# Keys times values of the first attention, computed per head pair: four matmuls of 32 stationary by 33 moving columns in place of one of 128 by 129

## The chip, the cores and the metric

The kernel runs on the 8 cores of one Trainium2 chip, every core with its own 4 of the 32 batch elements; nothing is exchanged between cores. The metric is the device time of the slowest core in microseconds. Before the change the median of three runs is 284.47 us (283.88 to 286.68).

## The reference, cut to what matters

Each batch element is 128 rows of 1024 numbers. Two layers follow each other, each an attention and a feed-forward part, every part added to x through a tanh gate. Only the first attention is changed:

```
qh = softmax over the 16 channels of a head,   of layernorm(x)
kh = softmax over the 1024 positions,          of ctx
kvs = einsum('bnhd,bnhe->bhde', kh, ctx per head)      # 8 heads of 16 x 16
out = einsum('bnhd,bhde->bnhe', qh, kvs)
```

The products of keys and values that are needed are thus 8 blocks of 16 by 16 on the diagonal of a 128 by 128 matrix. The softmax over positions needs the sum of the exponentials for each key channel; it comes out of the same matmul, from a column of ones beside the values.

The rest, in order: a low-rank mixture of experts (64 experts of rank 8, 16 chosen); a local attention of 8 heads with a window of 16 positions; a feed-forward part with quantised rows (gate, up, down).

## The kernel before, in words

Each engine has a program written out by hand, in a fixed order, and semaphores tie the programs together. The four batch elements (0 to 3) are staggered: the first two go through the first layer side by side, then the first layer of element a+2 is threaded between the second-layer parts of element a. The order of the calls in each engine's list (L810 to L1010 for TensorE) is thus the order of the work.

For the first attention of element a:

- `load_ctxT` (L284): SyncE loads ctx, transposed to positions on the partitions, 8 chunks of 128 positions, into a tile whose chunks are 129 columns wide. The 129th column is the column of ones, filled once by GpSimd (L332). One load is 128 partitions times 8 pieces of 512 bytes. `ctxT_own` serves elements 0, 2 and 3, and a part of the tile `pT0` serves element 1. All loads of SyncE are issued in one list; the loads of element 3 wait until `keys_values(2)` is done.
- `max_k`, `spread_max` (L1050, L640) give the maximum of each key channel, negated and spread over the partitions; `shift_k` (VectorE, L1060) adds it to all chunks, and `exp_k` (ScalarE, L438) takes the exponential into `key_buf`.
- `keys_values` (TensorE, L649): per chunk one float32 matmul, 128 key columns stationary, 129 columns moving, accumulated over the 8 chunks in bank 3. A float32 matmul runs as two weight loads and two matmul records, so it is 16 and 16 records.
- `scale_kvs` (VectorE, L1075): the reciprocal of column 128, then one operation that multiplies by it and by a mask `kv_mask` that holds tanh(gate) on the eight 16 by 16 blocks and zero elsewhere.
- `out0` (TensorE, L659) multiplies with the queries' exponentials, 16 records of 136 columns, and `norm_out0` (VectorE, L1084) divides by the denominators.

The tile calls `scores` (L732) and `attend` (L752) of the second attention work on 32 by 32 tiles on the array's diagonal; one group of `attend` is 64 matmuls, 128 records. `keys_values(2)` stands between the groups `attend(0, 0)` and `attend(0, 1)`; `keys_values(3)` stands between `attend(1, 0)` and `attend(1, 1)`, which `turn_whole(0, 1)` (8 records, L786) and `out0(3)` follow. At the start the order is `spread_max(0)`, `router_keys()` (which waits for the small load of the router's tables, L632), `keys_values(0)`, `spread_max(1)`, `out0(0)`, `keys_values(1)`, `out0(1)`. VectorE's order there is: copy of the router keys and `prepare`, `norm0_bias(0)`, `scale_kvs(0)`, `shift_k(1)`, `norm0_stats(1)`, `norm0_bias(1)`, `scale_kvs(1)`, `norm_out0(0)`.

## Time and profile before

| | |
|---|---|
| median of three runs | 284.47 us |
| profiled execution, slowest core (4), its own time and span | 293.2 us |
| same execution, spans of cores 0 to 3, 6, 7 | 274.8 to 283.8 us |
| granted TensorE clock, cores 4 and 5 | 0.816, 0.813 |
| granted TensorE clock, the other six | 0.897 to 0.909 |
| TensorE busy, core 2 | 218.9 us (77% of 283.8) |
| VectorE busy, core 2 | 190.3 us (67%) |
| ScalarE, GpSimd busy, core 2 | 77.3 us, 51.8 us |

In the profiled execution cores 4 and 5 were granted a lower TensorE clock than the others; the slowest of the six others is core 2 with 283.8 us. Its rows are read below. In the table, busy is the time in which at least one instruction of the engine ran. "issue" in a row means that the engine stood idle with nothing in the profile that it waited for.

### The profile page before, as it was taken

What the parts mean: (1) busy time and instruction counts of PE and PEld (TensorE: products, weight loads), DVE (VectorE), ACT (ScalarE), POOL (GpSimd) and SP (SyncE); (2) the same over time, 40 slices, a digit from 0 to 9 for tenths busy, and PEclk for the clock granted to TensorE, in tenths of its full rate; (3) what the DMA queues carried; (4) which work ended last, traced back from release to release, by engine and by line L of the source; (5) the groups of instructions that cost most, each with busy time, mean ns of one, the idle gap of its engine ahead of it and who ended that gap; (6) DMA issues with size and microseconds to landing.
All of it is one profiled execution on the core that took longest, in us unless ns stands there. A gap on an engine that the chain in (4) does not pass through costs nothing.

```text
span 293.2 us, 10378 instructions; the slowest of 8 cores (274.8 to 293.2 us)
## 1 busy us (share of the span) xinstructions
PE 237.0 (81%) x4776; PEld 144.1 (49%) x4776; DVE 190.4 (65%) x373; ACT 77.3 (26%) x102; POOL 51.8 (18%) x63
## 2 busy tenths in 40 slices
PE   0497699998789968998999999999895569481844
PEld 0497384443345764654547756464564554330311
DVE  1567942106327768294977589579379977678993
ACT  1131330002321412401146124121731320232530
POOL 1000300000002200024121020240012332508002
PEclk9999988888868876888888888899996557776895
DMA  6999489800920040000000000000000020000003
GB/s 169 280 332 326 126 122 148 160 0 12 361 96 4 4 148 2 0 6 2 2 2 6 2 2 2 4 4 0 4 4 4 4 76 2 4 2 37 36 0 143
DMA packets 7835, 19.38 MB, mean 66 GB/s; under 512 B 608, under 2 KB 4832, under 8 KB 7024
## 3 DMA queue, kind: packets, MB, share of 16 engines
q1 hardware_dynamic: 7360, 15.58, 16.6%
q0 software_dynamic: 432, 3.15, 6.8%
q8 instruction: 37, 0.61, 0.9%
q14 instruction: 6, 0.05, 0.1%
HBM read 19.77 MB, written 2.10 MB: 75 GB/s over the span
## 4 chain that ended last, share of the span: by engine, by line
PE 66%; DVE 16%; issue 10%; ACT 3%; DMA 3%; SPq 1%; POOL 1%; DVEq 0%
PE half_a L699 9%; PE half_a L715 6%; PE half_b L623 6%; PE half_a L623 5%; PE half_b L768 5%; PE half_b L747 5%; PE half_b L699 3%; PE half_b L715 3%; DMA probs<-in_router 3%; PE half_a L667 2%; PE half_a L747 2%; DVE st L1021 2%; PE half_a L691 2%; PE half_b L797 2%; PE half_a L768 2%
## 5 line engine op out<-in xcount | busy, mean ns | idle before, releaser
L349 POOL TENSOR_TENSOR rs<-ve,neg_half 128x1 f32<-128x1 f32 x16 | 9.6, 600 | 130.5 <-DVE ve L1026 130.5
L768 PE MATMUL half_b<-pT,v_exp 32*32 32x32 f32 x1536 | 19.7, 208 | 8.3 <-issue 8.1
L768 PEld LDWEIGHTS half_b<-pT,v_exp 32*32 32x32 f32 x1536 | 17.5, 121 | 14.2 <-issue 13.9
L356 POOL TENSOR_TENSOR probs<-probs,p_rs 128x512 f32<-128x512 f32 x12 | 12.5, 1047 | 64.3 <-DVE p_rs L1183 64.3
L747 PEld LDWEIGHTS half_b<-k_pad,q_exp 32*32 32x32 f32 x1536 | 15.5, 111 | 13.9 <-issue 13.8
L1021 DVE BATCH_NORM_STATS2 st<-rows_x 128x6 f32<-128x512 f32 x32 | 20.5, 682 | 0.4 <-DMA rows_x<-in_x 0.2
L747 PE MATMUL half_b<-k_pad,q_exp 32*32 32x32 f32 x1536 | 17.6, 199 | 3.5 <-issue 3.5
L699 PE MATMUL half_a<-aw,key_own 128*128 128x512 f32 x32 | 18.2, 714 | 0.0
L715 PE MATMUL half_a<-bw,query_own 128*128 128x512 f32 x32 | 16.5, 659 | 0.0
L623 PE MATMUL half_a<-ctx_in,const 128*128 128x512 f32 x24 | 15.3, 772 | 0.7 <-ACT query_own L470 0.7
L1181 DVE TENSOR_REDUCE p_sum<-probs 128x16 f32<-128x512 f32 x12 | 8.0, 670 | 9.9 <-ACT probs L489 9.9
L496 ACT ACTIVATE o_sb<-half_b,const 128x256 f32<-128x256 f32 x12 | 5.6, 470 | 32.9 <-PE half_b L768 32.9
L797 PE MATMUL half_b<-wu,w_cols 128*128 128x512 bf16 x24 | 7.7, 481 | 6.3 <-ACT w_cols L516 6.3
L1053 DVE TENSOR_REDUCE k_nmax<-ctx_in 128x1 f32<-128x1024 f32 x4 | 4.9, 1220 | 10.7 <-DMA ctx_in<-in_ctx 10.7
L489 ACT ACTIVATE probs<-probs 128x512 f32<-128x512 f32 x12 | 7.3, 626 | 15.2 <-DVE probs L1176 15.2
L1172 DVE TENSOR_REDUCE n_max<-half_b 128x16 f32<-128x512 f32 x12 | 8.1, 675 | 4.7 <-PE half_b L747 4.7
L768 PE MATMUL half_a<-bw,aw 32*32 32x32 f32 x512 | 7.1, 214 | 4.4 <-issue 4.4
L377 POOL TENSOR_TENSOR rows_x<-scaled_down,rows_x 128x512 f32<-128x512 f32 x6 | 7.5, 1267 | 14.5 <-DVE scaled_down L1275 14.5
L699 PEld LDWEIGHTS half_a<-aw,key_own 128*128 128x128 f32 x32 | 6.6, 222 | 6.8 <-issue 6.6
L623 PE MATMUL half_b<-o_sb,const 128*128 128x512 f32 x12 | 8.6, 852 | 1.3 <-DVE o_sb L1195 1.3
L715 PE MATMUL half_a<-bw,scaled_down 128*128 128x512 f32 x16 | 9.5, 721 | 0.0
L747 PE MATMUL half_a<-k_pad,aw 32*32 32x32 f32 x512 | 7.1, 211 | 2.8 <-issue 2.7
(215 smaller groups left out, 480.2 us busy)
## 6 DMA issues: line engine op xcount, KB each, us to landing
row_const<-in_rows SPq DMA_DIRECT2D x1, 2304.0 KB, 13.8
ctx_in<-in_ctx SPq DMA_DIRECT2D x4, 512.0 KB, 6.3
rows_x<-in_x SPq DMA_DIRECT2D x4, 512.0 KB, 13.2
aw<-in_AwT SPq DMA_DIRECT2D x1, 2048.0 KB, 14.2
bw<-in_BwT SPq DMA_DIRECT2D x1, 2048.0 KB, 19.6
out<-rows_x SPq DMA_DIRECT2D x8, 256.0 KB, 2.1
ctxT_own<-in_ctxT SPq DMA_DIRECT2D x3, 512.0 KB, 8.2
wg<-in_wgT POOLq DMA_DIRECT2D x1, 1024.0 KB, 10.9
```

The lines of the kernel that those rows point to most:

```text
L349: G.tensor_tensor(rs[i][:, n:n + 1], ve[i][:, n:n + 1], neg_half[:, :], ALU.pow).then_inc(rstd_done[i], 1)
L356: G.tensor_tensor(w, w, scale.unsqueeze(2).broadcast_to([P, TPB, 2 * HD]), ALU.mult).then_inc(w_done, 1)
L377: G.tensor_tensor(rows_x[c][:, half], scaled_down[h][:, half], rows_x[c][:, half], ALU.add).then_inc(out_ready[h], 1)
L623: mm = nc.tensor.matmul(ps[:, bank + n, :], lhsT, rhs[:, n * HALF:(n + 1) * HALF], start=True, stop=True)
L699: mm = nc.tensor.matmul(ps_a[a][:, 1, :], key_buf[a][:, j * P:(j + 1) * P], aw[:, j, :], start=(j == 0), stop=(j == NCH - 1))
L715: mm = nc.tensor.matmul(ps_a[a][:, 2 + n, :], zT[a][:, j * P:(j + 1) * P], bw[:, j, n * HALF:(n + 1) * HALF], start=(j == 0), stop=(j == N ...
L747: mm = nc.tensor.matmul(ps[c, i * 2 * HD:(i + 1) * 2 * HD], q_exp[b][c, t, :], k_pad[b % 2][c, t * HD:(t + 2) * HD], start=False, stop=(i ...
L768: mm = nc.tensor.matmul(ps[c, i * 2 * HD:(i + 1) * 2 * HD], v_exp[b][c, t, :], pT[b][c, t, :], start=True, stop=True)
L797: mm = nc.tensor.matmul(ps_bc[c][:, 2 + which, :], wholeT[h][which][:, j * P:(j + 1) * P], w[:, j, :], start=(j == 0), stop=(j == NCH - 1))
L1021: V.bn_stats(st[i][:, 6 * h:6 * h + 6], src[:, h * HALF:(h + 1) * HALF]).then_inc(stat[i], 1)
L1172: V.tensor_reduce(group(n_max[b // 3], g), s_ps, AX.X, ALU.max, negate=True).then_inc(max_done, 1)
L1181: V.tensor_reduce(group(p_sum[b // 3], g), group(probs[b], g), AX.X, ALU.add).then_inc(psum_done, 1)
```

## The change

Each chunk's keys and values are multiplied per pair of heads (32 channels), with a ones column of its own for each pair, so that four 32 by 33 products per chunk replace the 128 by 129 one. Pair n has key columns 32n to 32n+31 stationary, and its result goes to partitions 32n to 32n+31 of the same bank, columns 0 to 32. All 128 partitions (positions) are contracted as before. The ones columns now come with the load: the host lays ctx out as 4 times 33 columns per chunk, so a load is 128 partitions times one piece of 4224 bytes, and GpSimd's two fills fall away. `shift_k` and `scale_kvs` compute what they did, with access patterns in blocks of 32.

```diff
+PAIRED = (HEADS // 2) * (2 * HD + 1)
-        ctxT_own = sb("ctxT_own", [P, NCH, P + 1])
+        ctxT_own = sb("ctxT_own", [P, NCH, PAIRED])
-                load(ctxT_in[a][:, :, 0:P], ctxT[a, :, :, :], ctxT_loaded[a])
+                load(ctxT_in[a][:, :, :], ctxT[a, :, :, :], ctxT_loaded[a])
-                for ones_column in (ctxT_own[:, :, P], ctxT_beside[:, :, P]):
-                    G.memset(ones_column, 1.0).then_inc(filled, 1)
...
                 for j in range(NCH):
-                    mm = nc.tensor.matmul(ps_a[a][:, 3, 0:P + 1], key_buf[a][:, j * P:(j + 1) * P], ctxT_in[a][:, j, :],
-                                          start=(j == 0), stop=(j == NCH - 1))
+                    for n, c in enumerate(PAIRS):
+                        paired = slice(n * (2 * HD + 1), (n + 1) * (2 * HD + 1))
+                        mm = nc.tensor.matmul(ps_a[a][c, 3, 0:2 * HD + 1], key_buf[a][:, j * P + n * 2 * HD:j * P + (n + 1) * 2 * HD],
+                                              ctxT_in[a][:, j, paired], start=(j == 0), stop=(j == NCH - 1))
...
-                V.tensor_tensor(key_buf[a][:, :].rearrange("p (j c) -> p j c", c=P), ctxT_in[a][:, :, 0:P],
-                                ps_a[a][:, 0, 0:P].unsqueeze(1).broadcast_to([P, NCH, P]), ALU.add).then_inc(shift_done, 1)
+                by_pair = ctxT_in[a].rearrange("p j (c e) -> p j c e", e=2 * HD + 1)[:, :, :, 0:2 * HD]
+                spread = ps_a[a][:, 0, 0:P].rearrange("p (c e) -> p c e", e=2 * HD)
+                V.tensor_tensor(key_buf[a][:, :].rearrange("p (j c e) -> p j c e", c=HEADS // 2, e=2 * HD), by_pair,
+                                spread.unsqueeze(1).broadcast_to([P, NCH, HEADS // 2, 2 * HD]), ALU.add).then_inc(shift_done, 1)
...
-                V.reciprocal(k_rsum[:, a:a + 1], ps_a[a][:, 3, P:P + 1]).then_inc(krs_done, 1)
+                V.reciprocal(k_rsum[:, a:a + 1], ps_a[a][:, 3, 2 * HD:2 * HD + 1]).then_inc(krs_done, 1)
-                V.scalar_tensor_tensor(kvs[a][:, 0:P], ps_a[a][:, 3, 0:P], k_rsum[:, a:a + 1], kv_mask, ALU.mult, ALU.mult)\
+                of_pair = ps_a[a][:, 3, 0:2 * HD].unsqueeze(1).broadcast_to([P, HEADS // 2, 2 * HD])
+                in_blocks = lambda flat_cols: flat_cols.rearrange("p (c e) -> p c e", e=2 * HD)
+                V.scalar_tensor_tensor(in_blocks(kvs[a][:, 0:P]), of_pair, k_rsum[:, a:a + 1], in_blocks(kv_mask), ALU.mult, ALU.mult)\
```

## Rows read from the trace of the kernel before

**Rows 1.** Cores: span and mean granted clock, two of the eight
```profile
core 2: 283.8 us, clock 0.897
...
core 4: 293.2 us, clock 0.816
```

**Rows 2.** Page, core 2: busy, clock in 40 slices, instruction queue (packets, MB), chain
```profile
PE 218.9 (77%) x4776; PEld 137.8 (49%) x4776; DVE 190.3 (67%) x373; ACT 77.3 (27%) x102; POOL 51.8 (18%) x63
...
PEclk9999979999977997999999999999995558567779
...
q8 instruction: 37, 0.61, 0.9%
...
PE 50%; DVE 25%; issue 14%; ACT 4%; DMA 4%; POOL 2%; SPq 1%; DVEq 0%; POOLq 0%; ACTq 0%
```

**Rows 3.** Timeline, core 2, the start: start, duration, engine, line, operation, [idle before]
```profile
14.02 3.67 PE L636 MATMUL half_a<-probs 16*128 16x64 f32 x16 [5.09 <-DMA probs<-in_router]
...
17.62 3.50 PE L655 MATMUL half_b<-ctxT_own,key_own 128*128 128x129 f32 x16
...
19.32 0.15 DVE L1073 SCALAR_TENSOR_TENSOR nb<-mv,rs 128x1 f32<-128x1 f32 x1
...
21.15 0.17 DVE L1077 RECIPROCAL k_rsum<-half_b 128x1 f32<-128x1 f32 x1 [1.68 <-PE half_b L655]
...
23.98 1.86 PEld L655 LDWEIGHTS half_a<-pT,xs_up 128*128 128x128 f32 x16 [0.23 <-ACT xs_up L438]
23.98 2.05 PE L655 MATMUL half_a<-pT,xs_up 128*128 128x129 f32 x16
...
25.39 1.24 ACT L444 ACTIVATE scaled_down<-rows_x,nb,rs 128x1024 f32<-128x1024 f32 x1 [1.47 <-DVE nb L1073]
...
26.27 0.35 DVE L1081 SCALAR_TENSOR_TENSOR kvs<-half_a,k_rsum,const 128x128 f32<-128x128 f32 x1
```

**Rows 4.** Loads, core 2: size of one, median us from issue to landing
```profile
ctx_in<-in_ctx SPq DMA_DIRECT2D x4, 512.0 KB, 6.3
...
ctxT_own<-in_ctxT SPq DMA_DIRECT2D x3, 512.0 KB, 7.8
```

**Rows 5.** Timeline of TensorE's matmuls, core 2, around the third element's keys times values
```profile
97.49 0.87 PE L768 MATMUL half_b<-pT,v_exp 32*32 32x32 f32 x78
98.94 0.63 PE L768 MATMUL half_b<-pT,v_exp 32*32 32x32 f32 x50 [0.58 <-issue]
...
106.47 1.17 PE L768 MATMUL half_b<-pT,v_exp 32*32 32x32 f32 x67 [4.20 <-issue]
```

**Rows 6.** The same around the fourth element's
```profile
149.35 1.29 PE L768 MATMUL half_b<-pT,v_exp 32*32 32x32 f32 x128
151.22 2.06 PE L655 MATMUL half_a<-ctxT_own,key_own 128*128 128x129 f32 x16 [0.59 <-ACT key_own L438]
...
155.08 2.07 PE L667 MATMUL half_a<-kvs,query_own 128*128 128x136 f32 x16
...
157.19 0.56 DVE L1089 RECIPROCAL r_den<-half_a 128x64 f32<-128x64 f32 x1 [2.01 <-PE half_a L667]
```

**Rows 7.** The same in a stretch of tile matmuls alone
```profile
211.86 1.82 PE L747 MATMUL half_a<-k_pad,aw 32*32 32x32 f32 x118 [1.98 <-issue]
...
215.59 1.77 PE L747 MATMUL half_a<-k_pad,aw 32*32 32x32 f32 x116 [1.08 <-issue]
...
219.20 1.83 PE L768 MATMUL half_b<-pT,v_exp 32*32 32x32 f32 x120 [1.68 <-issue]
```

**Rows 8.** Line 655, core 2: ns min/median/max of one record, first and last start
```profile
L655 PE MATMUL half_b<-ctxT_own,key_own x16: 273/422/582, 17.6 to 20.8; 128*128 128x129 f32 x16
L655 PE MATMUL half_a<-pT,xs_up x16: 273/275/377, 24.0 to 25.8; 128*128 128x129 f32 x16
```

**Rows 9.** Stretch of core 2: PE, PEld, DVE, ACT, POOL busy, clock, DMA share, GB/s
```profile
208.00:232.00 24.00, 14.68 (x890) 12.68 (x893) 20.91 (x39) 6.14 (x12) 7.63 (x7) 0.58 0.08 27
```

**Rows 10.** Timeline, core 2: a VectorE operation over 16-element blocks
```profile
27.12 1.22 DVE L1092 TENSOR_TENSOR norm_own<-half_b,r_den 128x1024 f32<-128x1024 f32 x1
```

More of the change, by code:

```diff
@@ L133, in gated_layers @@
         ctx_in = [sb(f"ctx_in{i}", [P, T]) for i in range(2)]
-        ctxT_own = sb("ctxT_own", [P, NCH, P + 1])
-        ctxT_beside = pT0[:, :, :].rearrange("p a b -> p (a b)")[:, 0:NCH * (P + 1)].rearrange("p (j c) -> p j c", c=P + 1)
+        ctxT_own = sb("ctxT_own", [P, NCH, PAIRED])
+        ctxT_beside = pT0[:, :, :].rearrange("p a b -> p (a b)")[:, 0:NCH * PAIRED].rearrange("p (j c) -> p j c", c=PAIRED)
         norm_own = sb("norm_own", [P, T])
@@ L643, in spread_max @@
                 if a == 0:
-                    pe.wait_ge(filled, 5)
+                    pe.wait_ge(filled, 3)
                 if a >= 2:
@@ L1482, in chunked, with with_ones @@
         return wT.reshape(k // P, P, n).transpose(1, 0, 2)
+    def with_ones(cT):
+        pairs = cT.reshape(*cT.shape[:3], HEADS // 2, 2 * HD)
+        return np.concatenate([pairs, np.ones((*pairs.shape[:4], 1), np.float32)], axis=4).reshape(*cT.shape[:3], PAIRED)
     part, col = np.arange(P)[:, None], np.arange(2 * HD)[None, :]
@@ L1501 @@
         "ctx": a["ctx_4096"],
-        "ctxT": a["ctx_4096"].transpose(0, 2, 1).reshape(Bn, P, NCH, C),
+        "ctxT": with_ones(a["ctx_4096"].transpose(0, 2, 1).reshape(Bn, P, NCH, C)),
         "gates": np.concatenate([a["g_xattn"], a["g_ffn"]]),
```

## The prediction

> **What bounds the kernel now.** I read the cores first: in the profiled execution cores 4 and 5 ran at a lower granted clock, and the page's slowest core took 293.2 us [rows 1]. Of the others core 2 is slowest with 283.8 us, and the median of the runs, 284.47 us, lies 0.7 us above that. So I argue on core 2 and add my sum to 284.5; against the profiled execution's own 293.2 us that base stands 8.7 us lower, for the clock of the two cores alone. Core 2's page has TensorE busy for 77% and VectorE for 67% of the span, and its chain of waits gives TensorE 50%, VectorE 25% and "issue" 14% [rows 2]. Issue is the surprise: idle time with no wait behind it. The timeline shows where it lies: TensorE stops in the middle of a group of tile matmuls, after 78 of 128 records and after 61 of 128 in the next group [rows 5], and in a stretch of tile matmuls alone again and again [rows 7]. Between two such breaks of rows 7 there are some 127 matmul records (118 of the line and 9 after it, or 116 and 11), with as many weight loads. The instruction queue moved 0.61 MB in 37 packets [rows 2], and 9552 records over 37 is 258: one packet holds about 127 matmul records with their loads. So a break is TensorE waiting for its next packet of instructions. In rows 7 the work goes on at 211.86, 215.59 and 219.20: a packet of tile matmuls, 1.3 us of work at the warm clock [rows 6], costs 3.5 to 3.7 us. I take 3.5 us as the least time between two packet borders. The break of 4.20 us in rows 5 comes while the loads of element 3 run; there the packet came later still.
>
> This is what the change must be read against: it makes 64 matmul records out of 16, 48 more per element and 192 in all (and 192 weight loads), or one and a half packets.
>
> **Shorter loads.** A ctxT load is 1024 pieces of 512 bytes and becomes 128 of 4224. Its median time to landing is 7.8 us against 6.3 us for the same bytes in 4096-byte pieces [rows 4], in queues of unequal length. At the start one ctxT load stands ahead of the router's table, for which TensorE waited 5.09 us until 14.02 [rows 3]. Between nothing and 1.5 us I take -0.8 us.
>
> **Keys times values, element 0.** It takes 3.50 us [rows 3], at the slower of the two clocks (422 ns a record against 275 later, [rows 8]; the granted clock has no row yet there). How 128 by 33 tiles run is not in the trace. The nearest rows are the 32 by 32 tiles: 128 records in 1.29 us [rows 6], 10 ns each, and 1.8 us at the slow clock [rows 7], 14 ns. By these, 64 records take 0.9 us here and 0.65 us later. The upper bound of tiles that do not overlap with each other is 33/129 of 2.05 us over 16, times 64: 2.1 us, no gain. I take the overlap. Of the 2.6 us saved only part counts: VectorE works until 19.5 (19.32 plus 0.15) and then starts the reciprocal, now at 21.15 [rows 3]. So -1.7 us; bounds 0 and -1.7.
>
> **The clock.** Those 2.6 us of dense matmul come just before the clock rises (a record of 273 ns exists in the first group, [rows 8]). Without them the rise may come after `out0(0)`, whose 16 records then cost about 1.5 us more (3.50 against 2.05), and perhaps after `out0(1)` too. Bounds 0 and +2.5; I take +1.2.
>
> **Element 1.** Its matmuls run from 23.98 to 26.03, its scaled result is there at 26.62, and ScalarE's exponential that `out0(1)` also needs ends at 26.63 [rows 3]. A shorter block wins nothing: 0. Behind it would be that exponential.
>
> **Elements 2 and 3: packet borders.** Counting from the breaks of rows 5 with 96 records more by then, the borders move. Around element 2 they fall at the start of `attend(0, 0)`, at the start of `keys_values(2)`, and inside `attend(0, 1)` after 62 records. The first two of these packets are thin: 1.3 us, and 0.65 + 0.65 us, each costing 3.5. Against that, the earlier borders (74 to 92 us) come sooner relative to the loads that delayed two of them, and element 3's load is shorter, so part of the 4.20 us [rows 5] goes. Gain and loss together -1.0 us; bounds -3 and +2.5.
>
> Around element 3 there are 144 records more. A border falls some 65 records before the end of `attend(1, 0)`, at 149.9; the next at the end of `keys_values(3)`, the third two records before the end of `attend(1, 1)`. With 3.5 us for each, `turn_whole(0, 1)` starts at 156.9 and `out0(3)` at 157.5, now 155.08 [rows 6]. VectorE had idled 2.01 us for it at 157.19, so all of it counts: +2.4 us; bounds 0 and +3.5. The 1.4 us saved in the matmuls vanish in the wait for the packet.
>
> Both stretches become sparse in time. Where the tile matmuls stood with such breaks, PE was busy 14.68 of 24 us and the granted clock was 0.58 on the mean, mostly the lower level [rows 9]. Some of `out0` and of the transposes may then run slow: +0.9 us (0 to +3).
>
> **The late stretch** has the same work with borders moved by half a packet. Its first thin packet begins earlier, and eight intervals instead of six lie before `project_o(2)`: +0.5 us (-1.5 to +2).
>
> **VectorE, ScalarE, GpSimd.** `shift_k` reads in blocks of 32: an operation in blocks of 16 over the same 1024 elements takes 1.22 us [rows 10], as a plain one does. `scale_kvs` stays at 0.35 us. GpSimd's two fills lie in its idle start. Nothing for these; if blocks did cost, `shift_k` would delay elements 0 and 1 directly.
>
> **Sum:** -0.8 - 1.7 + 1.2 + 0 - 1.0 + 2.4 + 0.9 + 0.5 = +1.5 us, so **286.0 us**. Its own range is 283 to 289.5.
>
> **The two rules that bear on it.** The breaks above set the price. The Trainium skill, Runtime: NRT & Kernel Launch, section Instruction fetch mechanics, says that TensorE's instructions come in blocks of 16 KiB, 256 instructions, and that crossing a border is mostly hidden. The size agrees with 0.61 MB in 37 packets; that it is hidden, rows 5 and 7 contradict. By that rule the time would be 282.5 us (a rival below).
> Weight loads ran for 1.86 us beside 2.05 us of matmul on the same rows of the array [rows 3]. TensorE: Matmul & The Clock Gate, of the Trainium skill, says in Part 3, The mechanism, that a weight load runs beside matmuls in flight only where its row group differs. Here all four tiles use all rows. The trace disagrees for whole-array matmuls, and no row shows it for column tiles; by the rule the time would be 293.1 us (also below).
>
> **Rivals.**
> Main case, as summed, 40%.
> *Faster, 22%.* The thin packets cost nothing because the borders fall elsewhere or other waits cover them, and the clock holds. Then -0.8 - 1.7 - 2.0 for the loads' share of the breaks, -0.7 for element 3 (ScalarE's `w_rows` comes next) give 279.3 us. For it: cores differ by 9 us, from 274.8 to 283.8, and late packets are part of that. Against it: the breaks recur in the same places.
> *Tiles one after another, 18%.* No gain at element 0 and no clock loss there: -0.8 - 1.0 + 2.4 + 0.3 + 0.5 gives 285.9 us. The longer block at elements 2 and 3 hides in the packet wait.
> *Weight loads exposed, 10%; the slower side.* Each of 64 records then takes load plus matmul, 29 + 32 ns warm (a quarter of 1.86 and of 2.05 us over 16), 3.9 us warm and 6.7 us slow (times 3.50/2.05). Element 0: +3.2, element 1: +1.8, elements 2 and 3: +0.9 and +1.6 beyond the packets, with -0.8 - 1.0 + 2.4 + 0.5: 293.1 us. It decides once a load and matmul pair needs more than 55 ns at the slow clock. Rows 3 speak against it for whole-array matmuls, nothing for tiles.
> *Packets hidden, 10%.* -0.8 - 1.7 + 1.2 - 0.7 gives 282.5 us. Rows 7 speak against it.
>
> **How the numbers follow.** 1% is 2.8 us, about what a measurement of this kernel can tell from no change. Under 281.6 lie four fifths of the faster case, a third of the hidden one and little of the main one: 23%. Over 287.3 lie three tenths of the main case, a quarter of the serial one and all of the exposed one: 27%. Within 1%: 50%. The range 279.5 to 290.5 leaves out the exposed case and half of the faster one.
>
> **What would show it.** Right: 64 records of line 655's successor in 0.7 us; `out0(3)` starting over 1.5 us later after the start of `attend(1, 0)` than the 5.73 us of now; breaks at the end of `attend(0, 0)`, of `keys_values(3)` and of `attend(1, 1)`; the reciprocal of element 0 following `norm0_bias(0)` at once. Wrong: no such breaks; the records at 30 or 60 ns each; the router's load landing no earlier.

## The result and the profile after

The changed kernel takes 291.52 us (median of 5 runs), the kernel before 283.88 us in the same series: ratio 1.0276, 95% interval 1.0229 to 1.0323. It is slower, and outside the range given. (As in all comparisons here, runs in which one die ran at a lower clock are left out.) In the profiled execution the spans are

```profile
core 2: 284.6 us, clock 0.889
...
core 4: 280.6 us, clock 0.887
core 5: 288.9 us, clock 0.884
```

against 274.8 to 283.8 us of the undisturbed cores before [rows 1]. Averaged over the comparable runs (for the kernel before those of the later series, whose spans are on record), the median of the eight spans went from 280.6 to 286.0 us and the slowest from 284.3 to 289.8 us; the time lies 1.8 us above the slowest span in each kernel. The runs of the kernel before in these averages take 286.1 us by their mean, and 283.88 us was its median in the series of this ratio. The changed kernel was timed in that series alone, so its loss is 7.6 us by its own series and 5.5 us against the later runs of the kernel before.

Page of core 2 of the changed kernel: busy time, clock in 40 slices, instruction queue, chain; to be held against [rows 2].

```profile
PE 215.5 (76%) x4968; PEld 134.2 (47%) x4968; DVE 190.3 (67%) x373; ACT 77.4 (27%) x102; POOL 51.8 (18%) x61
...
PEclk9999999999979589999995999999985557776898
...
q8 instruction: 39, 0.64, 1.0%
...
PE 52%; DVE 22%; issue 14%; ACT 5%; DMA 3%; POOL 2%; SPq 1%; DVEq 0%; POOLq 0%; ACTq 0%
```

TensorE has 192 records more and is busy 3.4 us less. The instruction queue moved 39 packets instead of 37. The clock goes down to 5 tenths in the fourteenth and the twenty-second slice, where before no slice ahead of the thirty-first was below 7. The timeline of the start (start, duration, engine, line, operation, [idle before]):

```profile
11.91 3.67 PE L635 MATMUL half_a<-probs 16*128 16x64 f32 x16 [4.34 <-DMA probs<-in_router]
...
15.51 1.11 PE L656 MATMUL half_b<-ctxT_own,key_own 128*32 128x33 f32 x64
...
17.21 0.15 DVE L1076 SCALAR_TENSOR_TENSOR nb<-mv,rs 128x1 f32<-128x1 f32 x1
17.27 0.16 DVE L1080 RECIPROCAL k_rsum<-half_b 128x1 f32<-128x1 f32 x1
17.39 1.24 ACT L443 ACTIVATE query_own<-rows_x,nb,rs 128x1024 f32<-128x1024 f32 x1 [5.57 <-DVE nb L1076]
17.47 0.35 DVE L1086 SCALAR_TENSOR_TENSOR kvs<-half_b,k_rsum,const 128x128 f32<-128x128 f32 x1
...
18.69 3.99 PE L668 MATMUL half_b<-kvs,query_own 128*128 128x136 f32 x16 [1.35 <-ACT query_own L443]
...
22.61 0.96 PE L656 MATMUL half_a<-pT,xs_up 128*32 128x33 f32 x64
...
24.31 2.09 PE L668 MATMUL half_a<-kvs,scaled_down 128*128 128x136 f32 x16 [0.73 <-issue]
```

The block of 64 tile records takes 1.11 us where 16 whole ones took 3.50 [rows 3], and the reciprocal follows the bias operation at once. The scaled result is there at 17.82 us, but `out0(0)` starts at 18.69: it now waits for ScalarE's exponential of the queries, which ends at 18.63 (17.39 plus 1.24). And it takes 3.99 us, 434 ns a record by the median, as long as the records of `out0(2)` further on, where the granted clock is 0.50; before it was 279 ns. I read this as a clock that had not risen. The column of the granted clock does not show it: it says 1.00 for the stretch from 18 to 22 us. The listing of line 656 (ns min/median/max, first and last start) shows what a tile record costs:

```profile
L656 PEld LDWEIGHTS half_b<-ctxT_own,key_own x64: 128/158/162, 15.5 to 16.3; 128*32 128x32 f32 x64
L656 PE MATMUL half_b<-ctxT_own,key_own x64: 242/246/263, 15.5 to 16.4; 128*32 128x33 f32 x64
```

Each record lasts 246 ns, but the 64th starts 0.86 us after the first, 13.7 ns from start to start. The whole matmul before needed 213 ns from start to start for its 129 columns (17.6 to 20.8 us for 16 records, [rows 8]); 33 columns at that pace would be 55 ns, and 13.7 is a quarter of it. So the four column tiles run beside each other, and their weight loads beside them. TensorE around element 2:

```profile
88.69 1.26 PE L769 MATMUL half_b<-pT,v_exp 32*32 32x32 f32 x127 [0.69 <-issue]
92.39 0.21 PE L769 MATMUL half_b<-pT,v_exp 32*32 32x32 f32 x1 [2.44 <-issue]
92.53 1.11 PE L656 MATMUL half_a<-ctxT_own,key_own 128*32 128x33 f32 x64
93.57 1.07 PE L769 MATMUL half_b<-pT,v_exp 32*32 32x32 f32 x62
96.10 1.12 PE L769 MATMUL half_b<-pT,v_exp 32*32 32x32 f32 x66 [1.46 <-issue]
97.15 4.00 PE L668 MATMUL half_a<-kvs,query_own 128*128 128x136 f32 x16
```

The breaks stand one record before the end of `attend(0, 0)` and after 62 records of `attend(0, 1)`, as forecast. The break of 4.20 us [rows 5] is gone; breaks of 2.44 and 1.46 us stand in the place of 0.58 and 4.20, and `out0(2)` runs slow. Around element 3:

```profile
144.13 1.29 PE L769 MATMUL half_b<-pT,v_exp 32*32 32x32 f32 x128
146.01 0.75 PE L656 MATMUL half_a<-ctxT_own,key_own 128*32 128x33 f32 x62 [0.59 <-ACT key_own L437]
148.56 0.25 PE L656 MATMUL half_a<-ctxT_own,key_own 128*32 128x33 f32 x2 [1.80 <-issue]
148.74 1.48 PE L769 MATMUL half_b<-pT,v_exp 32*32 32x32 f32 x125
152.11 0.32 PE L769 MATMUL half_b<-pT,v_exp 32*32 32x32 f32 x3 [1.89 <-issue]
152.35 1.03 PE L787 MATMUL half_b<-const_bf,w_rows 128*128 128x128 bf16 x8
153.18 3.62 PE L668 MATMUL half_a<-kvs,query_own 128*128 128x136 f32 x16
```

`out0(3)` starts 9.05 us after `attend(1, 0)`, before 5.73 [rows 6], and takes 3.62 us, before 2.07. The same two breaks, at the same records, stand in all eight cores (0.95 to 1.80 us and 1.40 to 2.12 us). That a break is a wait for instructions can be read from the transfers: on core 2 packets of the instruction queue start at 146.10 and 149.78 us, and TensorE goes on 2.46 and 2.33 us later, at 148.56 and 152.11. Of the 121 breaks over 0.7 us marked "issue" on the eight cores, 105 end 2.1 to 2.7 us after the start of such a packet.

The granted clock of the stretch (columns as in [rows 9]) says why `out0(3)` is long:

```profile
149.50:156.30 6.80, 4.91 (x84) 4.73 (x71) 1.11 (x2) 0.47 (x1) 0.00 (x0) 0.50 0.02 5
```

0.50 is the 1.2 GHz level. To see all of this on more than one core, I took the start of each call on every core whose trace holds all matmul records (4 cores of the kernel before and of tiles_align, 6 of the others) and the median of them:

```
start of                 before   after   difference
out0(0)                   20.91   19.19    -1.72
out0(1)                   25.83   24.82    -1.01
attend(0, 0)              92.43   89.02    -3.41
turn_rows(2)             113.24  111.56    -1.68
attend(1, 0)             146.65  144.99    -1.66
out0(3)                  152.19  153.78    +1.59
attend(1, 2)             154.19  157.22    +3.03
turn_whole(1, 0)         194.06  198.38    +4.32
project_o(2)             230.08  234.34    +4.26
inner_down(3, 1)         275.91  279.89    +3.98
```

The start gains up to 3.4 us, half of it is lost around element 2, and element 3 costs 4.7 us (-1.66 to +3.03). A start by itself can be off by more than a us: in before_nops below, whose TensorE does the same work as the kernel before, `attend(1, 0)` starts at 147.96 us. The stretch from there to `out0(3)` is firmer, 5.54 us in both; that from `attend(0, 0)` to `turn_rows(2)` is not, 20.8 and 22.1 us.

### The profile page after: what moved, and what is told of

Read it like the earlier page. It is cut to its first block, busy times and chain, and to the rows that moved or that the text cites. A ratio compares the mean times of both kernels' runs of the same rounds, so it can differ in the third digit from the quotient of the medians.

```text
span 288.9 us, 10760 instructions; the slowest of 8 cores (280.6 to 288.9 us)
## 1 busy us (share of the span) xinstructions
PE 218.2 (76%) x4968; PEld 137.4 (48%) x4968; DVE 190.3 (66%) x373; ACT 77.4 (27%) x102; POOL 51.8 (18%) x61
## 4 chain that ended last, share of the span: by engine, by line
PE 53%; DVE 22%; issue 13%; ACT 4%; DMA 4%; POOL 2%; SPq 1%; DVEq 0%; POOLq 0%; ACTq 0%
PE half_a L700 7%; PE half_a L716 5%; PE half_b L748 4%; PE half_b L622 4%; DMA probs<-in_router 4%; PE half_a L668 4%; PE half_b L769 3%; PE half_a L622 3%; PE half_b L700 3%; DVE st L1022 3%; PE half_a L748 3%; PE half_b L716 2%; DVE am L1243 2%; PE half_a L692 2%; PE half_b L668 1%
## 5 line engine op out<-in xcount | busy, mean ns | idle before, releaser
L769 PEld LDWEIGHTS half_b<-pT,v_exp 32*32 32x32 f32 x1536 | 17.7, 122 | 14.6 <-issue 14.3
L748 PEld LDWEIGHTS half_b<-k_pad,q_exp 32*32 32x32 f32 x1536 | 14.8, 104 | 10.1 <-issue 10.0
L748 PE MATMUL half_b<-k_pad,q_exp 32*32 32x32 f32 x1536 | 16.8, 193 | 2.6 <-issue 2.6
L700 PE MATMUL half_a<-aw,key_own 128*128 128x512 f32 x32 | 15.0, 605 | 0.0
L716 PE MATMUL half_a<-bw,query_own 128*128 128x512 f32 x32 | 14.9, 604 | 0.0
L622 PE MATMUL half_a<-ctx_in,const 128*128 128x512 f32 x24 | 11.5, 601 | 0.7 <-ACT query_own L469 0.7
L748 PE MATMUL half_a<-k_pad,aw 32*32 32x32 f32 x512 | 7.7, 219 | 3.6 <-issue 3.6
L1094 DVE RECIPROCAL r_den<-half_a 128x64 f32<-128x64 f32 x3 | 1.7, 558 | 12.5 <-PE half_a L668 12.5
L769 PEld LDWEIGHTS half_a<-bw,aw 32*32 32x32 f32 x512 | 6.4, 123 | 7.1 <-issue 7.1
L622 PE MATMUL half_b<-o_sb,const 128*128 128x512 f32 x12 | 7.8, 779 | 2.5 <-DVE o_sb L1200 2.5
```

The lines of the kernel that those rows point to most:

```text
L622: mm = nc.tensor.matmul(ps[:, bank + n, :], lhsT, rhs[:, n * HALF:(n + 1) * HALF], start=True, stop=True)
L700: mm = nc.tensor.matmul(ps_a[a][:, 1, :], key_buf[a][:, j * P:(j + 1) * P], aw[:, j, :], start=(j == 0), stop=(j == NCH - 1))
L716: mm = nc.tensor.matmul(ps_a[a][:, 2 + n, :], zT[a][:, j * P:(j + 1) * P], bw[:, j, n * HALF:(n + 1) * HALF], start=(j == 0), stop=(j == N ...
L748: mm = nc.tensor.matmul(ps[c, i * 2 * HD:(i + 1) * 2 * HD], q_exp[b][c, t, :], k_pad[b % 2][c, t * HD:(t + 2) * HD], start=False, stop=(i ...
L769: mm = nc.tensor.matmul(ps[c, i * 2 * HD:(i + 1) * 2 * HD], v_exp[b][c, t, :], pT[b][c, t, :], start=True, stop=True)
```

## The experiments

Two theories. **P**: packet borders. Where a border of TensorE's instruction stream falls into a short piece of work, the next packet comes late, and that is the loss; tiles only matter by the number of instructions they add. **C**: the clock. Taking away the dense matmul block lets the clock fall, and that makes the loss wherever the borders are. Every kernel was timed against the kernel before, in the same series. Starts of calls are medians of the cores, unless a core is named.

**The layout without the tiles (layout_only).** New load, new blocked VectorE operations, one whole matmul per chunk in the elements of the list `WHOLE`, here all four:

```diff
+WHOLE = (0, 1, 2, 3)
...
+                    mm = nc.tensor.matmul(ps_a[a][:, 3, 0:PAIRED], key_buf[a][:, j * P:(j + 1) * P], ctxT_in[a][:, j, :],
+                                          start=(j == 0), stop=(j == NCH - 1))
```

> The new layout and loads (128 pieces of 4224 bytes, ones columns from the host) with one 128 by 132 matmul per chunk for all four elements, so as many TensorE instructions as before. Theory P (packets of instructions cost the time): as before or a little faster, 282.5 to 284 us. Theory C (the granted clock falls because the four-tile matmuls keep the array less busy): the same, 282.5 to 284. Rival L (the new layout or its blocked VectorE operations cost the time): 288 or more.

Ratio 0.9998 (0.9948 to 1.0049). The router's matmuls start at 12.86 us, before 12.76; the last product at 276.4 us, before 275.9. Layout, loads and VectorE's blocks together neither cost nor gain more than 0.5%. Core 3 of this kernel, the start; its block is as long as that of whole matmuls before:

```profile
11.68 3.67 PE L636 MATMUL half_a<-probs 16*128 16x64 f32 x16 [3.63 <-DMA probs<-in_router]
15.28 3.89 PE L655 MATMUL half_b<-ctxT_own,key_own 128*128 128x132 f32 x16
```

**The changed kernel with short pieces in the load (short_pieces).** A pitch of 133 columns, so 1024 pieces of 528 bytes:

```diff
+PITCH = PAIRED + 1
...
+        ctxT_own = sb("ctxT_own", [P, NCH, PITCH])
```

> The changed kernel with a chunk pitch of 133 columns in SBUF, so that a load is again 1024 pieces (528 bytes each). If the longer pieces were worth the 0.8 us of the prediction or more: 292 to 294 us. If they are worth nothing: 291.5. Rival L: the same as the changed kernel or faster.

Ratio 1.0212 (1.0082 to 1.0342, two comparable runs), not apart from the changed kernel's. The router's matmuls start 0.4 us later than there, `project_v(1)` 1.8 us later, from element 3 on the two are within about 1 us, and the last product starts 0.1 us later: what the long pieces win at the start, if it is they that win it, does not reach the end.

**No-operations as padding (before_nops).** The kernel before with 96 no-operations per element:

```diff
+                for _ in range((96, 96, 96, 96)[a]):
+                    pe.nop(nofuse=True)
```

> The kernel before, with 96 no-operation instructions of TensorE behind each keys times values (as many instructions as the change adds, at the same places, with the matmuls untouched). Theory P: the same loss behind element 3 as in the changed kernel, and no gain at the start: 288 to 292 us. Theory C: 284 to 285 us, since the array works as before.

Ratio 0.9992 (0.9941 to 1.0043), but the page shows why that says nothing on P:

```profile
q8 instruction: 37, 0.61, 1.0%
```

Still 37 packets: these no-operations never came into TensorE's stream. The padding had to be made of real work.

**Tiles in elements 0 and 1 alone (mixed).** Elements 2 and 3 have the whole matmul of layout_only:

```diff
+WHOLE = (2, 3)
```

> The changed kernel with four tiles per chunk for elements 0 and 1 only, and one 128 by 132 matmul per chunk for elements 2 and 3. Theories P and C: the gain of the start stays (2.5 us by the medians of the cores) and the loss at element 3 is gone: 281 to 283.5 us. If the loss comes from where the packet borders fall at all, whatever the element: 286 us or more, since 96 records still shift them.

One comparable run, 287.58 us, so no ratio; it lies 4 us above what both theories gave, and in the third case named, borders that cost whatever the element. The trace is the use of it: `attend(0, 0)` starts at 90.0 us (before 92.4), and `attend(1, 0)` at 146.25 (before 146.65): the gain is gone by element 2, although element 2 has the old matmul. TensorE on core 3:

```profile
93.15 0.18 PE L773 MATMUL half_b<-pT,v_exp 32*32 32x32 f32 x1 [1.98 <-issue]
93.27 2.06 PE L655 MATMUL half_a<-ctxT_own,key_own 128*128 128x132 f32 x16
...
99.39 0.99 PE L773 MATMUL half_b<-pT,v_exp 32*32 32x32 f32 x93
103.58 0.50 PE L773 MATMUL half_b<-pT,v_exp 32*32 32x32 f32 x35 [3.20 <-issue]
```

The breaks stand where 96 records more put the borders. Element 3 costs nothing here, the last product starts at 276.0 us (before 275.9).

**The kernel before, made as long (before_pad).** This is the test of P alone: the dense matmul in all four elements, and 96 real TensorE instructions more per element.

```diff
+                for k in range((0, 48, 24, 24)[a]):
+                    c = PAIRS[k % len(PAIRS)]
+                    nc.tensor.matmul(ps_a[a][c, 3, 0:2 * HD], ones[:, 0:2 * HD], ones[:, 0:2 * HD], start=True, stop=True)
```

> The kernel before, with idle products put in so that TensorE's instruction stream gets as long as the changed kernel's: tile matmuls of 32 by 32 ones ahead of the real ones, 48 calls at element 1 and 24 each at elements 2 and 3 (four instructions a call, so 96 more per element, those of element 0 put at element 1). The first real matmul overwrites what they leave, so the result is the same. The dense 128 by 129 matmul stays in all four elements. Theory P (packet borders make the loss): around element 3 the borders fall where the changed kernel has them, out0(3) starts 7.5 to 9 us after attend(1,0) instead of 5.5, and the time is 289 to 291.5 against 286 here, ratio 1.010 to 1.020, with 38 or 39 instruction packets. Theory C (the missing dense work and the low clock make it): out0(3) starts at most 6.5 us after attend(1,0), the clock stays high there and the time is 285.5 to 287.5.

Ratio 1.0281 (1.0254 to 1.0308), 39 packets. The kernel before with idle products is as slow as the changed one. Core 2 around element 3:

```profile
151.42 1.29 PE L771 MATMUL half_b<-pT,v_exp 32*32 32x32 f32 x128
153.30 0.63 PE L656 MATMUL half_a<-ones 128*32 128x32 f32 x48 [0.59 <-ACT key_own L438]
153.86 2.05 PE L658 MATMUL half_a<-ctxT_own,key_own 128*128 128x129 f32 x16
155.84 1.25 PE L771 MATMUL half_b<-pT,v_exp 32*32 32x32 f32 x125
159.10 0.25 PE L771 MATMUL half_b<-pT,v_exp 32*32 32x32 f32 x3 [2.00 <-issue]
159.28 0.62 PE L789 MATMUL half_b<-const_bf,w_rows 128*128 128x128 bf16 x8
159.73 2.07 PE L670 MATMUL half_a<-kvs,query_own 128*128 128x136 f32 x16
```

The second break stands in the same place as in the changed kernel, three records before the end of `attend(1, 1)`, and so in all eight cores; at the end of `keys_values(3)`, where the changed kernel has its first, none of them has one over 0.7 us. `out0(3)` starts 7.96 us after `attend(1, 0)` by the cores' medians, 2.4 us more than before, and takes 2.07 us here, at the full clock. It lost 1.0 us at `out0(1)`, where 48 idle products at the slow clock stand in the way, and 3.1 us between `attend(0, 0)` and `turn_rows(2)`, where before_nops too lies 1.3 us over the kernel before. The idle products are not free themselves: they run for 1.03 us at element 1, 0.62 to 0.87 us at element 2 and 0.63 us at element 3, where 2.4 us are thus the break of 2.00 us (core 2) and some 0.6 us of products. Of the 6.5 us by which the last product comes later, at most 2.5 us are the products' own time; the rest is that of breaks and of the clock behind them. P is shown for the sign and for most of the size; the ratio itself went over the 1.020 expected.

**Tiles in element 3 alone (tiles3).**

```diff
+WHOLE = (0, 1, 2)
```

> The changed kernel with the column tiles in element 3 alone; elements 0 to 2 have the whole 128 by 132 matmul. Up to element 3 it should go as the kernel before does (attend(1,0) at 146.7 to 147.6 us, not 145). Only half a packet moves behind it. Theory P: the borders around element 3 are one at the end of keys_values(3) or in attend(1,1), one fewer than in the changed kernel; the loss there is 0 to 1.5 us and the time 286 to 288. Theory C (sparse tiles at the place of the dense block drop the clock): the clock falls after attend(1,0) as in the changed kernel, out0(3) takes 3.4 us instead of 2.0, loss 1.5 to 3.5 us, time 288 to 290.

Ratio 1.0153 (1.0127 to 1.0179), at the upper end of C's range and over the 286 to 288 us that P gave, but not by C's mechanism. `out0(3)` starts 5.90 us after `attend(1, 0)`, and from there to `attend(1, 2)` it takes 4.1 us, before 2.0. Core 3:

```profile
151.49 0.80 PE L672 MATMUL half_a<-kvs,query_own 128*128 128x136 f32 x5
153.49 1.54 PE L672 MATMUL half_a<-kvs,query_own 128*128 128x136 f32 x11 [1.20 <-issue]
```

The records run at the full clock, here and in six more cores, and in six of the eight the block is long because a border lies inside it. These six cores have two breaks of 0.9 to 1.5 us within 4 us, and their clock held. With 48 records more, the losses stand in other places: 1.6 us behind element 3 as well.

**The borders moved by 32 and 64 records (shift64, shift128).** The changed kernel with 16 and 32 idle products ahead of the matmuls of element 1 (the line of shift64; shift128 has 32 in its place):

```diff
+                for k in range((0, 16, 0, 0)[a]):
```

> The changed kernel with 16 idle tile products (64 instructions, 32 records) ahead of the matmuls of element 1, where TensorE has slack: every packet border behind them comes 32 records earlier. Theory P: around element 3 there are still three borders between the start of attend(1,0) and out0(3), the last now 34 records ahead of the end of attend(1,1); time as the changed kernel within 1 us (290.5 to 292.5; ratio to the kernel before 1.015 to 1.028). Theory C: also the same. This is the control for the next one.

> The changed kernel with 32 idle tile products (128 instructions, 64 records) ahead of the matmuls of element 1: borders 64 records earlier. Theory P: the first of the three borders around element 3 moves to the start of attend(1,0), into a wait that is there anyway, the second to the end of attend(1,0); out0(3) starts 5.5 to 7 us after attend(1,0) instead of 8.8, and the time is 287 to 289.5, 2 to 3.5 us below the changed kernel. Theory C: the tiles are as sparse as before and the clock falls as before; no gain, 290.5 to 292.5.

shift64: 1.0158 (1.0124 to 1.0192). Element 3 as in the changed kernel, as expected (9.21 us to `out0(3)`, which takes 3.3 us). Ahead of it a loss and a gain cancel: `attend(0, 0)` starts 2.6 us later than in the changed kernel, and from there to `turn_rows(2)` it takes 20.0 us instead of 22.5. Behind element 3 it takes 121.5 us instead of 122.7. The last product comes only 0.7 us earlier than in the changed kernel, so most of the difference between the two ratios is none that the traces show. shift128: `out0(3)` starts 6.62 us after `attend(1, 0)`, and the stretch to `attend(1, 2)` takes 8.9 instead of 12.2 us, as P said. But the ratio is 1.0239 (1.0190 to 1.0288): the products in the start, at the slow clock, put `turn_rows(0)` 3.4 us later than in the changed kernel. Local forecast right, total missed.

**Borders as before behind 83 us (mixed_align).** Tiles in elements 0 and 1, and 16 idle products in `spread_max(2)`, at 84 to 88 us, so that 128 records more stand there, about one packet:

```diff
+                for k in range((0, 0, 16, 0)[a]):
+                    c = PAIRS[k % len(PAIRS)]
+                    nc.tensor.matmul(ps_a[a][c, 0, 0:2 * HD], ones[:, 0:2 * HD], ones[:, 0:2 * HD], start=True, stop=True)
```

> Tiles in elements 0 and 1, the whole matmul in elements 2 and 3, and 16 idle tile products (64 instructions) ahead of spread_max(2), at 83 us: with the 96 records of elements 0 and 1 that makes 128 more, one packet, so from there on every border falls where the kernel before has it. Theory P (borders alone decide behind the start): attend(0,0) starts at 89 to 90.5 us as in the changed kernel, attend(0,0) to turn_rows(2) takes 20 to 21 us as before (mixed without the products: 22.8), element 3 and the rest as before, so all of the start's gain of 2 to 3.4 us reaches the end: ratio to the kernel before 0.988 to 0.995, cores' median span 277 to 279. Rival (the start's gain is taken up by another wait, whatever the borders): attend(1,0) at 146 to 147 us and ratio 0.997 to 1.003.

Ratio 1.0033 (0.9980 to 1.0085). `attend(0, 0)` started at 95.3 us, not at 90. Of the 5.3 us, 3.0 already stood at `scores(0, 0)`, ahead of the idle products and in instructions that mixed has too: so much lies between two executions. From `scores(0, 0)` to `attend(0, 0)` it took 22.1 us, mixed 19.7. In that stretch the packets of the instruction queue start 3.3 to 4.5 us apart (cores 1, 3 and 5), so 64 instructions more are paid there, and more than their share of a packet. From `attend(1, 0)` on the times are those of the kernel before (129.5 us to the last product, before 129.3), as P says; the start's gain was lost ahead of it, so the rival's ratio came out.

**The changed kernel with two paddings (tiles_align).** Idle products in `spread_max(2)` and `spread_max(3)`:

```diff
+                for k in range((0, 0, 16, 16)[a]):
```

> The changed kernel whole, with 16 idle tile products ahead of spread_max(2) and 16 ahead of spread_max(3), at 83 and 139 us: borders around element 2 as in the kernel before, around element 3 as in shift128, and behind it as before (256 records more, two packets). Theory P: start as in the changed kernel (attend(0,0) at 89 to 90.5 us), element 2 in 20 to 21 us, turn_rows(2) to attend(1,2) in 42.4 us instead of 45.7, the rest 122 us: cores' median span 278 to 281, ratio 0.990 to 1.003, against 1.028 of the changed kernel. Theory C (sparse tiles and the clock make the loss): ratio over 1.012.

Ratio 1.0089 (1.0009 to 1.0169). `attend(1, 0)` to `attend(1, 2)` takes 8.7 us instead of 12.2. All four elements have the sparse tiles and the kernel has 128 instructions more than the changed one, and its last product comes 2.5 us earlier. The upper end of the interval lies over C's 1.012, so the ratio alone does not rule C out; the stretch at element 3 speaks against it as the main cause, and late_shift below settles it. The loss of mixed_align at `attend(0, 0)` is here too (93.0 us against 89.0).

**The dense block back at element 3 (dense3_pad).** Whole matmul in element 3, with 24 idle products ahead of it in `keys_values(3)`, so borders as in the changed kernel:

```diff
+WHOLE = (3,)
...
+                for k in range((0, 0, 0, 24)[a]):
```

> The changed kernel with the whole 128 by 132 matmul in element 3 and 24 idle tile products (96 instructions) ahead of it: all borders stay where the changed kernel has them, and only the dense block differs. Of the changed kernel's 4.7 us at element 3 the part of the borders (2.4 in before_pad) should stay and the part of the clock go: attend(1,0) to out0(3) 8 us (changed kernel 8.8), out0(3) 2.1 us instead of 3.4, time 1.5 to 2.5 us below the changed kernel, ratio 1.016 to 1.023. If the clock had no part: out0(3) still takes 3.4 us, ratio 1.024 to 1.030.

Ratio 1.0212 (1.0101 to 1.0323, two comparable runs). `out0(3)` came 8.5 us after `attend(1, 0)` and still took 3.4 us. Core 0:

```profile
152.79 0.25 PE L776 MATMUL half_b<-pT,v_exp 32*32 32x32 f32 x3 [2.15 <-issue]
...
153.72 3.44 PE L675 MATMUL half_a<-kvs,query_own 128*128 128x136 f32 x16
```

Expected was 2.1 us for `out0(3)`; this step of P missed. The dense block of 2.1 us did not keep the clock up: it fell in 7 of 8 cores, in before_pad, with the same borders and nearly the same block, in 3 of 8, each time behind a single break (1.7 to 2.2 us and 1.5 to 2.2 us). So my split of element 3 into borders and a missing dense block does not hold.

**One padding, right ahead of element 3 (late_shift).** The changed kernel with 128 idle instructions in `spread_max(3)`, at 141 to 145 us on the cores counted:

```diff
+                for k in range((0, 0, 0, 32)[a]):
```

> The changed kernel with 32 idle tile products (128 instructions) ahead of spread_max(3) alone, at about 139 us. Up to there everything is as in the changed kernel. Around element 3 the borders fall where shift128 has them, and behind it where the kernel before has them. Theory P: attend(1,0) still starts at about 145 us, out0(3) 5.7 to 6.7 us after it instead of 8.8, out0(3) itself 2.0 to 2.7 us instead of 3.4, and all of the 3 to 3.7 us gained reaches the end: cores' median of the last product 276 to 277 us (changed kernel 279.9, before 275.9), ratio to the kernel before 0.998 to 1.010. Theory C (the loss at element 3 is the sparse tiles and the clock, wherever the borders are): 8 us or more to out0(3), ratio 1.02 to 1.03.

Ratio 1.0043 (1.0001 to 1.0085), against 1.0276 of the changed kernel; by their own times, which leave out how fast the kernel before was in each series, 287.1 against 291.6 us. Core 2:

```profile
143.25 1.29 PE L772 MATMUL half_b<-pT,v_exp 32*32 32x32 f32 x128
145.12 0.76 PE L659 MATMUL half_a<-ctxT_own,key_own 128*32 128x33 f32 x64 [0.59 <-ACT key_own L437]
145.81 0.72 PE L772 MATMUL half_b<-pT,v_exp 32*32 32x32 f32 x61
147.90 0.77 PE L772 MATMUL half_b<-pT,v_exp 32*32 32x32 f32 x67 [1.36 <-issue]
148.60 0.62 PE L790 MATMUL half_b<-const_bf,w_rows 128*128 128x128 bf16 x8
149.06 2.07 PE L671 MATMUL half_a<-kvs,query_own 128*128 128x136 f32 x16
```

The tiles run in one piece, one break of 1.36 us is left of two, `out0(3)` starts 5.81 us after `attend(1, 0)` and takes 2.07 us. The clock between the same two times that had 0.50 above (TensorE is further on in its work here):

```profile
149.50:156.30 6.80, 6.11 (x215) 4.63 (x215) 4.30 (x6) 1.38 (x2) 0.00 (x0) 1.00 0.01 2
```

It fell in one core of eight here, in the changed kernel in seven. By the cores' medians `attend(1, 0)` to `attend(1, 2)` takes 8.06 us (changed 12.23, before 7.54). `attend(1, 0)` starts 2.0 us later than in the changed kernel: 0.9 us is lost between `turn_rows(2)` and there, with the padding; 1.1 us stood before it. The last product starts at 276.6 us, against 279.9.

**Tiles in element 0 alone (tiles0).**

```diff
+WHOLE = (1, 2, 3)
```

> The changed kernel with tiles in element 0 alone: 48 records more (96 instructions), all of them ahead of 20 us. Theory P: out0(0) starts 1.7 us earlier than before (19.1 to 19.3 us); what is left of it at attend(1,0) and at the end depends on where the borders then fall: at element 3 no border between the end of attend(1,0) and out0(3) is added, so the ratio is 0.990 to 1.008. Rival (tiles at element 0 cost through the later rise of the clock, and the loss stays): ratio 1.01 to 1.02.

Ratio 1.0106 (1.0059 to 1.0153): slower, where P was to allow 1.008 at most. `out0(0)` starts 1.2 us earlier than before, `out0(1)` 0.6 us later, since the records of `out0(0)` ran for 3.99 us, as in the changed kernel. The rest is lost at borders: 1.2 us in `out0(3)` and 1.9 us behind it. The second is near the 1.6 us of tiles3, which has the same 48 records more from there on.

Read together, by the number of records ahead of element 3 and behind it beyond those of the kernel before (about 128 are one packet, so 128 and 256 put the borders back where they were), the last stretch sorts by borders, whatever runs ahead of it:

```
kernel         records more   attend(1,0) to attend(1,2)   attend(1,2) to the last product
before             0 / 0             7.5                       121.7
layout_only        0 / 0             7.6                       121.2
before_nops        0 / 0             7.5                       121.2
mixed_align      128 / 128           7.6                       121.9
mixed             96 / 96            8.0                       121.8
late_shift       208 / 256           8.1                       121.6
tiles_align      208 / 256           8.7                       121.4
shift128         208 / 256           8.9                       122.2
tiles0            48 / 48            8.8                       123.6
tiles3             0 / 48           10.0                       123.3
before_pad       144 / 192          10.0                       122.5
dense3_pad       144 / 192          11.9                       122.8
short_pieces     144 / 192          12.0                       122.0
changed          144 / 192          12.2                       122.7
shift64          176 / 224          12.5                       121.5
```

At element 3 borders alone do not decide: with 144 records more the stretch takes 10.0 us with the dense block of before_pad and 11.9 with that of dense3_pad, where the clock fell in more of the cores. No kernel beat the kernel before. mixed is the nearest of those with tiles by its trace, at no gain.

## Why the prediction failed, step by step

**The base.** I took 284.5 us, the median on record. In the series of the comparison the kernel before took 283.88 us, so the base was 0.6 us too high and the change cost 7.6 us, not 5.5: 6.1 more than the +1.5 of the sum. In the later series the kernel before had medians of 285.3 to 286.2 us over the comparable runs. My reason for the base, that the time lies 0.7 us above the slowest undisturbed core, compared two executions: within one it lies 1.8 us above.

**Shorter loads, -0.8 us: too large, if it is anything.** layout_only has the loads and starts the router's matmuls 0.1 us later than before; short_pieces starts them 0.4 us later than the changed kernel, and ends with it. Over all kernels the medians of this start are 12.00 to 13.04 us with the long pieces (eleven kernels) and 12.76 to 13.38 with the short ones (four), so up to some 0.4 us may be real. What one core shows (11.91 us against 14.02 [rows 3]) is its place in the spread of cores, 11.4 to 14.3 us in the changed kernel.

**Element 0, -1.7 us: too large.** From the router's matmuls to `out0(0)` it is 6.78 us, before 8.15: -1.37 us, and on core 2 -1.06. I took the gain to end where VectorE comes free. But `out0(0)` needs the queries' exponential too, and it ends 6.73 us after the start of the router's matmuls in both kernels, on every core counted: past that point the shorter block gains nothing. That `out0(0)` started 1.72 us earlier, as the term says, is luck: 0.35 us of it stood before the router's matmuls. **The clock, +1.2: too low.** `keys_values(1)` starts 3.92 us after `out0(0)`, before 2.17: +1.75 us. **Element 1, 0: not the whole story.** `out0(1)` came 1.0 us earlier; with `out0(0)` slow, its own matmuls were what was late, and they are shorter. The exponential that I had behind them had moved up with VectorE's work (it ends at 22.75 us on core 2). With all that the start stood at -1.0 us at `out0(1)`, forecast -1.3: the misses nearly cancel.

**Element 2, -1.0 us: about right.** From `out0(1)` to `turn_rows(2)` the changed kernel gained 0.7 us more, by another way than I summed: 2.4 us gained until `attend(0, 0)`, where the borders fell better (before_pad, with the same borders and no tiles, gained as much from `scores(0, 0)` to `project_v(1)`: 1.5 us for the stretch instead of 4.8), and 1.7 us lost behind it. Both are little more than the spread of that stretch: before_nops takes 1.3 us more there than the kernel before.

**Element 3, +2.4 and +0.9: the step that failed, in size.** It cost 4.7 us, of 3.3 forecast for it with element 2's clock. Two of the three borders show as breaks within two records of where I counted them (after 62 records of `keys_values(3)`, three ahead of the end of `attend(1, 1)`); at the first, inside `attend(1, 0)`, no core shows a break. The term of the borders measured +3.25 us (`attend(1, 0)` to `out0(3)`: 5.54 before, 8.79 after). On core 2 the first late packet let TensorE go on 4.43 us after the start of `attend(1, 0)`, where I had 4.05; the second followed 3.55 us later, as I took it; and the small transposes behind it ran at the slow clock (0.83 us to `out0(3)` on core 2). The term of the clock measured +1.44 us on `out0(3)` against +0.9 for this and element 2 together; at element 2 it is part of the 1.7 us. I treated the two as separate risks. The runs show that they come together: with two breaks the clock fell in seven of eight cores of the changed kernel, and where the same tiles had one break instead of two (late_shift), in one of eight. It is no rule that I can state: the eighth core of the changed kernel held its clock through breaks of 0.95 and 2.12 us, tiles3 held it in six cores through two breaks (0.9 to 1.5 us), and dense3_pad lost it in seven behind one.

**The late stretch, +0.5 us:** +0.95 us. Up to `turn_whole(1, 0)` it lost 1.29 us, most of it at a border 12 records ahead of the end of `attend(2, 0)`; before_pad loses 1.2 us there too, and shift64 and shift128 at most 0.2. Behind it 0.3 us came back. Core 2 of the changed kernel:

```profile
195.38 1.19 PE L769 MATMUL half_b<-pT,v_exp 32*32 32x32 f32 x116
197.54 0.31 PE L769 MATMUL half_b<-pT,v_exp 32*32 32x32 f32 x12 [0.97 <-issue]
```

**The sum.** The stages came to +4.0 us where I had +1.5. Of these 2.5 us, 1.4 are element 3, 0.45 the late stretch, and 0.3 each the start and element 2. Over all comparable runs the cores' median rose by 5.4 us and not by 4.0: 1.4 us that I can't put into a stage. The last 2 us of the 7.6 are there in the series of the comparison alone, in which the kernel before was faster than in all later ones; no run shows why.

**The rivals.** The faster case falls by the breaks, which came where they were counted. Tiles one after another and weight loads exposed fall by the 64 records in 1.11 us, with their weight loads in 0.97 us beside them. The Trainium skill, TensorE: Matmul & The Clock Gate, Part 3, The mechanism, lets a weight load run beside matmuls in flight only where its row group differs; here all tiles use the same rows, and the trace disagrees for column tiles as it did for whole matmuls. Packets hidden falls by the breaks and by before_pad: 192 records of idle products in the dense kernel cost 2.8%, 8 us of 285.3, of which their own time is at most 2.5 us. The Trainium skill, Runtime: NRT & Kernel Launch, Instruction fetch mechanics, calls the crossing of a block mostly hidden. The trace disagrees: TensorE stood idle for 1.80 and 1.89 us at two borders around element 3.

**The chances.** Slower had 27%, the main case's upper end the largest part of it (12%), weight loads 10%. The cause that came had no case of its own beyond the main case's upper end: the late packets and the clock going wrong together at element 3. I had its bounds (+3.5 and +3) and left out their sum.

**What stays open.** Why the clock fell in 7 cores of dense3_pad and 3 of before_pad, with the same borders and nearly the same block at element 3; why a padding of 64 instructions at 84 to 88 us costs more than a quarter of a packet; and how much of the 1.0276 belongs to its series, as the changed kernel was not timed again beside late_shift and before_pad.

## What to carry to other kernels

Count the instructions of an edit as well as their time: a cheaper block of four times as many instructions moves every packet border behind it, and in a kernel with breaks marked "issue" that decides more than the block. Before such an edit is judged, pad the old kernel with as many real idle instructions, and move the new one's borders by a padding at one slack place; the changed kernel went from 1.028 to 1.004 that way, and its last product came 3.3 us earlier. When two risks start from the same idle time, give their joint case a price and a chance.

## What the runs showed of the hardware

- Sixty-four float32 column-tile records with weights of their own take 1.11 us at the slow clock and 0.76 us at the full one. From start to start it is 13.7 and 9.0 ns, while each lasts some 246 and 197 ns.
- A packet border can cost more than it did before when cheap work is added: 192 records of idle tile products, 144 of them ahead of element 3, turned the 5.5 us from `attend(1, 0)` to `out0(3)` into 8.0; the products themselves take 0.63 us of that.
- TensorE goes on some 2.4 us after the start of the instruction queue's packet: in the changed kernel that is the median over 121 breaks, and 2.33 to 2.46 us at the two of element 3 on core 2.
- No-operations without a wait left no instructions in TensorE's stream (37 packets with and without).
- The start of the router's matmuls, and with it everything behind, differs by over 2 us between cores of one execution (11.4 to 14.3 us in the changed kernel), more than the load's pieces make.
